# One ring for all row gathers, six rows gathered ahead of each stage, and reordered attention and adding stages

**Profile.** How to read it: one execution, slowest core, us unless ns; L and a number is a source line. 1 busy time by engine, 2 the same in 40 slices (tenths; PEclk the granted TensorE clock), 3 DMA queues, 4 the chain that set the end, 5 groups by cost and what they waited for, 6 DMA issues and landing times. The chain is left out here.

```text
span 4875.6 us, 30472 instructions
## 1 busy us (share of the span) xinstructions
PE 2345.5 (48%) x8870; PEld 1413.8 (29%) x8870; DVE 2974.1 (61%) x3609; ACT 933.1 (19%) x1345; POOL 3540.1 (73%) x3150
## 2 busy tenths in 40 slices
PE   7810155666477770000342223047766477775652
PEld 3400033433344440000342223012222244443331
DVE  8865066665677764666632222046666599997774
ACT  0011011111244441111000000024444111111110
POOL 8777676662777726777488888877775677777777
PEclk9955555555699995555555555568888678877776
DMA  1034234332244432222122222245543111111100
GB/s 27 10 120 143 36 87 89 82 84 63 88 145 146 145 138 74 64 78 65 32 5 5 5 5 5 5 115 159 156 151 123 32 29 29 31 27 30 27 25 9
DMA packets 348967, 327.80 MB, mean 67 GB/s; under 512 B 223275, under 2 KB 295862, under 8 KB 347596
## 3 DMA queue, kind: packets, MB, share of 16 engines
q1 hardware_dynamic: 85600, 236.67, 13.6%
q0 software_dynamic: 144256, 45.62, 9.8%
q10 hardware_dynamic: 118944, 43.56, 3.7%
HBM read 170.38 MB, written 156.58 MB: 67 GB/s over the span
## 5 line engine op out<-in xcount | busy, mean ns | idle before, releaser
L1353 POOL DMA_INDIRECT sum_table<-e_add_rows,e_add_idx x392 | 654.5, 1670 | 174.8 <-issue 118.3
L534 POOL DMA_INDIRECT d_ring<-g_table,pos x392 | 390.9, 997 | 217.4 <-issue 124.1
L534 POOL DMA_INDIRECT c_ring<-x_table,pos x392 | 397.7, 1015 | 202.5 <-issue 125.6
L534 POOL DMA_INDIRECT b_ring<-h_table,src x392 | 406.3, 1036 | 177.3 <-issue 114.7
L534 POOL DMA_INDIRECT g_ring<-x_table,pos x392 | 410.9, 1048 | 169.7 <-issue 119.1
L344 POOL DMA_INDIRECT x_dst<-in_x,dst x392 | 432.9, 1104 | 129.0 <-issue 129.0
L1889 PE MATMUL g_pX<-w,g_h_T 128*128 128x512 f32 x784 | 440.2, 712 | 173.8 <-DVEq L1746 173.8
L534 POOL DMA_INDIRECT f_ring<-con_table,pos x392 | 417.6, 1065 | 133.4 <-issue 126.5
L1709 POOL DMA_INDIRECT out_x<-g_out_rows,end_index x392 | 425.8, 1086 | 119.5 <-issue 119.5
L1618 PE MATMUL f_pH<-f_T,w2in 128*128 128x448 f32 x672 | 316.8, 617 | 274.2 <-DVE f_T L1510 274.2
L1400 PE MATMUL e_pS<-e_values,e_equal 128*128 128x17 f32 x784 | 168.6, 374 | 416.3 <-DVEq L1373 416.3
(11 more groups left out here) (342 smaller groups left out, 5248.3 us busy)
## 6 DMA issues: line engine op xcount, KB each, us to landing
f_sums<-sum_table ACTq DMA_DIRECT2D x126, 238.0 KB
sum_table<-c_zero SPq DMA_DIRECT2D x39, 715.0 KB, 5.3
g_table<-c_g SPq DMA_DIRECT2D x42, 448.0 KB, 2.4
h_table<-a_xp SPq DMA_DIRECT2D x28, 560.0 KB, 3.5
a_x<-in_x SPq DMA_DIRECT2D x28, 448.0 KB, 6.0
b_h_node<-h_table ACTq DMA_DIRECT2D x28, 448.0 KB, 4.6
b_x_node<-in_x SPq DMA_DIRECT2D x28, 448.0 KB, 3.5
x_table<-b_x_node SPq DMA_DIRECT2D x28, 448.0 KB, 2.5
```

The costliest lines, as they stand in the source:

```text
L534: pool.indirect_dma_start(out=ring[:, t, :], out_offset=None, in_=table, in_offset=bass.IndirectOffsetOnAxis(ap=idx[:, c * C + t:c * C + t ...
L1353: pool.indirect_dma_start(out=g.sums[b], out_offset=bass.IndirectOffsetOnAxis(ap=aidx[:, c % 2, t:t + 1], axis=0), in_=add[:, c % 2, t, :] ...
```

**Timings so far.**

| | us |
|---|---|
| median of 3 runs (lowest to highest) | 4888.4 (4885.79 to 4892.55) |
| the profiled execution | 4877.32 |
| its span in the trace | 4875.6 |

**Reference program.**

```python
h = relu(layernorm(x)); x = x + gat(h)        # e = leaky_relu(a_src[src] + a_dst[dst]); softmax over dst; sum of alpha * h[src]
h = relu(layernorm(x)); x = x + sage2(h)      # two times: mean over dst of h[src], @ W_l + h @ W_r
h = relu(layernorm(x)); x = x + conical(h)    # segment_sum over both directions of 16 features, / degree, two dense layers
h = relu(layernorm(x)); x = x + relational(h) # basis weights by edge type, tanh attention, sum over dst
```

**Modification.**

- One ring `g.ring` for all stages, and their semaphores `g.rows` last over the stages. Each of a, b, c and f ends on POOL with waits for the stage's stores (and for the ring) and the first six (`AHEAD`) gathers of the next stage's chunk 0; the next stage starts chunk 0 at the seventh.
- POOL gathers the whole chunk 0 of f at the head of e, then runs an `iota` that DVE waits for (`powers`), and the first six of f's chunk 1 after e's last scatter.
- a: `hot_high` compares with `highs`, in PSUM, in place of a slice of `wide`; two temporaries share older space.
- b: DVE's second `add_x1("n", ...)` moves from behind `less_max` to behind the next chunk's `dst_scores`. PE's `turn` and `turn_back` stand side by side, the three `project`s lie elsewhere.
- e: `eqb` and `rank` are gone. A lane's power of two is an 18th column of the summed values; a lane is the first of its equals if the sum isn't over twice its own power. `eq` has two buffers.

```diff
@@ stage_tables
+        highs = w.bank[:, Norm.USED:Norm.USED + HIGH]
@@ pool
                     in_offset=bass.IndirectOffsetOnAxis(ap=g.dstI[:, t:t + 1], axis=0)).then_inc(rows, 16)
+            pool.wait_ge(src_here, 16)
+            for b in range(2):
+                pool.wait_ge(xp_stored[b], 16 * (NC // 2))
+            gather_rows(pool, g.XP, ring_of(g, XW)[:, 0], g.srcI, 0, g.rows["b"][0], hi=AHEAD)
             pool.wait_ge(rows, 16 * ET)
@@ hot_high
-                                        bc_tile(wide[:, 0:HIGH], C), ALU.is_equal)
+                                        bc_tile(highs, C), ALU.is_equal)
@@ gather_rows
+AHEAD = 6
-def gather_rows(pool, table, ring, idx, c, sem):
-    for t in range(C):
+def gather_rows(pool, table, ring, idx, c, sem, lo=0, hi=C):
+    for t in range(lo, hi):
@@ stage_attention, pool
-                gather_rows(pool, g.XP, ring[:, c % 2], g.srcI, c, rows[c % 2])
+                gather_rows(pool, g.XP, ring[:, c % 2], g.srcI, c, rows[c % 2], lo=0 if c else AHEAD)
+            pool.wait_ge(ring_free, EC - 1)
+            pool.wait_ge(pos_kept, EC)
+            pool.wait_ge(edges_stored, 16 * EC)
+            for b in range(2):
+                pool.wait_ge(xn_stored[b], 16 * (NC // 2))
+            gather_rows(pool, g.T1, ring_of(g, F)[:, 0], g.posI, 0, g.rows["c"][0], hi=AHEAD)
@@ stage_attention, vector
-                add_x1("n", 2 * c + 1)
-                if more:
                     w.finish(dve, n, hd[:, 1 - c % 2])
                     dve.drain()
                 values(c)
                 if more:
                     dst_scores(c + 1)
+                add_x1("n", 2 * c + 1)
                 sums(c)
@@ stage_attention, tensor (the new loop whole)
+            quads("n", 0)
+            project("n", 0)
+            quads("n", 1)
+            for c in range(EC):
+                more = c + 1 < EC
+                if c:
+                    quads("e", c - 1)
+                mx.turn(pe, c, most[:, C - 1:C])
+                mx.turn_back(pe, c)
+                project("n", 2 * c + 1)
+                pe.wait_ge(cum_ready, c + 1)
+                if c:
+                    pe.wait_ge(kept, c)
+                nc.tensor.matmul(prow, cum[:, C - 1:C].to_broadcast([P, K1]), g.ident[:], start=True, stop=True).then_inc(cum_rowed, 1)
+                if c:
+                    project("e", c - 1)
+                if more:
+                    quads("n", 2 * c + 2)
+                pe.wait_ge(kept, c + 1)
+                nm.turn(pe, c, run[:, :, C - 1])
+                nm.turn_back(pe, c)
+                if more:
+                    project("n", 2 * c + 2)
+                    quads("n", 2 * c + 3)
@@ stage_sage_first, pool (stage_third_layer ends in the same way, with e_stored, n_stored and T3)
+            pool.wait_ge(ring_free, EC - 1)
+            for b in range(2):
+                pool.wait_ge(g_stored[b], 16 * ((EC + NC) // 2))
+            gather_rows(pool, g.TG, ring[:, 0], g.posI, 0, g.rows["d"][0], hi=AHEAD)
@@ stage_symmetric, pool
+            gather_rows(pool, g.T2, ring_of(g, CON)[:, 0], g.posI, 0, g.rows["f"][0])
+            nc.gpsimd.iota(power_i[:], pattern=[[0, 1]], base=(127 + 63) << 23, channel_multiplier=-(1 << 23)).then_inc(powers, 1)
             for c in range(EC):
...
+            gather_rows(pool, g.T2, ring_of(g, CON)[:, 1], g.posI, 1, g.rows["f"][1], hi=AHEAD)
             wait_added(pool, EC - 1)
@@ stage_symmetric, vector
             nc.vector.memset(val[:], 1.0)
+            dve.wait_ge(powers, 1)
+            nc.vector.tensor_copy(power[:], power_i[:].bitcast(f32))
+            dve.drain()
+            nc.vector.tensor_scalar(twice[:], power[:], 2.0, None, ALU.mult)
+            for a in range(2):
+                nc.vector.tensor_copy(val[:, a, :, CW], power[:, 0:1].to_broadcast([P, C]))
...
-                nc.vector.tensor_tensor(eqb[:], eq[:], bc_tile(g.before[:], C), ALU.mult)
...
-                nc.vector.tensor_reduce(rank[:], eqb[:], AX.X, ALU.add)
-                nc.vector.scalar_tensor_tensor(out=shift[:], in0=rank[:], scalar=0.0, in1=shift[:], op0=ALU.is_equal, op1=ALU.mult)
+                dve.wait_ge(summed, c + 1)
+                nc.vector.tensor_scalar(first[:], sums[:, :, CW], twice[:, 0:1], None, ALU.is_le)
+                dve.drain().then_inc(sums_read, 1)
+                nc.vector.tensor_tensor(shift[:], first[:], shift[:], ALU.mult)
@@ stage_symmetric, tensor and scalar
+                    pe.wait_ge(sums_read, c)
+                act.wait_ge(sums_read, c + 1)
@@ stage_third_layer, pool
-            for c in range(EC):
+            for c in range(1, EC):
...
+                gather_rows(pool, g.T2, ring[:, c % 2], g.posI, c, rows[c % 2], lo=AHEAD if c == 1 else 0)
```

More of the change, by code:

```diff
@@ L372, in edge_flags @@
                 dve.drain()
+                nc.vector.memset(edge0, 1.0)
                 nc.vector.tensor_copy(g.same0[:], g.same[:])
@@ L547, in stage_attention @@
         w = g.norm
-        ring = sb("ring", [P, 2, C, XW])
+        ring = ring_of(g, XW)
         hd, prod, z = sb("h_dst", [P, 2, C, F]), sb("prod", [P, C, F]), sb("z", [P, C, F])
@@ L1227, in _ @@
                     pool.wait_ge(ring_free, c - 1)
-                gather_rows(pool, g.TG, ring[:, c % 2], g.posI, c, rows[c % 2])
+                gather_rows(pool, g.TG, ring[:, c % 2], g.posI, c, rows[c % 2], lo=0 if c else AHEAD)
         @block.vector
@@ L1322, in stage_symmetric @@
         SW = lambda name: g.lasting(f"e_{name}")
-        eq, eqb = sb("equal", [P, C, P]), sb("equal_before", [P, C, P])
-        val, add = sb("values", [P, 2, C, CW]), sb("add_rows", [P, 2, C, CW])
+        eq = sb("equal", [P, 2, C, P])
+        val, add = sb("values", [P, 2, C, CW + 1]), sb("add_rows", [P, 2, C, CW])
+        power_i, power, twice = sb("power_i", [P, 1], i32), sb("power", [P, 1]), sb("twice_power", [P, 1])
         aidx = sb("add_idx", [P, 2, C], i32)
-        rank, shift = sb("rank", [P, C]), sb("shift", [P, C])
+        first, shift = sb("first", [P, C]), sb("shift", [P, C])
         pB = ctx.enter_context(nc.psum_tensor("e_pB", [P, C * P], f32))
         pS = ctx.enter_context(nc.psum_tensor("e_pS", [P, 512], f32))
-        val_ready, spread, eq_ready, summed, add_ready, idx_ready = (
-            S(x) for x in ("val_ready", "spread", "eq_ready", "summed", "add_ready", "idx_ready"))
+        sums = pS[:, 0:C * (CW + 1)].rearrange("p (t w) -> p t w", w=CW + 1)
+        powers, val_ready, spread, eq_ready, summed, sums_read, add_ready, idx_ready = (
+            S(x) for x in ("powers", "val_ready", "spread", "eq_ready", "summed", "sums_read", "add_ready", "idx_ready"))
         R = len(g.sums)
@@ L1442, in stage_third_layer @@
         cr = Carry(nc, ctx, g, "f_sum", CON, pm[0:CON, 0:P], pm[:, P:P + CON])
-        rows = [SW(f"rows{b}") for b in range(2)]
+        rows = g.rows["f"]
         here, n_here, n_stored = ([S(f"{x}{b}") for b in range(2)] for x in ("here", "n_here", "n_stored"))
@@ L1478, in _ @@
         def _(pool):
-            for c in range(EC):
+            for c in range(1, EC):
                 if c > 1:
                     pool.wait_ge(ring_free, c - 1)
-                gather_rows(pool, g.T2, ring[:, c % 2], g.posI, c, rows[c % 2])
+                gather_rows(pool, g.T2, ring[:, c % 2], g.posI, c, rows[c % 2], lo=AHEAD if c == 1 else 0)
+            pool.wait_ge(ring_free, EC - 1)
+            pool.wait_ge(e_stored, 16 * EC)
+            for b in range(2):
+                pool.wait_ge(n_stored[b], 32 * (NC // 2))
+            gather_rows(pool, g.T3, ring_of(g, F)[:, 0], g.posI, 0, g.rows["g"][0], hi=AHEAD)
         @block.vector
@@ L1716, in _ @@
                     pool.wait_ge(ring_free, c - 1)
-                gather_rows(pool, g.T3, ring[:, c % 2], g.posI, c, rows[c % 2])
+                gather_rows(pool, g.T3, ring[:, c % 2], g.posI, c, rows[c % 2], lo=0 if c else AHEAD)
                 if c > 2:
@@ L1943, in build @@
         g.norm = Norm(nc, g)
+        g.ring = sb("ring", [P, 2, C * XW])
+        g.rows = {stage: [g.lasting(f"{stage}_rows{a}") for a in range(2)] for stage in "bcdfg"}
         with ExitStack() as early:
```

57 lines of the change are left out of this document (21 added, 36 removed).

**Forecast.** POOL was taken to bound a, d, e and g, b its own loop, c and f their own pace; terms -78 -2 -34 -42 +33 +10 -1 +6 -10 -6 sum to -124 us from 4888: 4764, range 4738 to 4812.

**After the run.** The edit saved 2.5% of the run time.

| | before | changed |
|---|---|---|
| median, us | 4890.5 (4885.8 to 4892.9, 4 runs) | 4767.3 (4762.5 to 4776.5, 4 runs) |
| the profiled execution | 4877.3 | 4776.5 |
| its span | 4875.6 | 4774.8 |

The ratio of changed to before is 0.9752, with a 95% interval from 0.9735 to 0.9768: 123 us less, where the prediction was 4764 with a range from 4738 to 4812. The two profiled executions differ by only 101 us. The one of before lies some 13 under its median and the one of the changed kernel 9 over its own, so a stage by stage comparison of these two alone leaves 22 us unexplained.

A forecast was written before the change was run, and what follows sets the result against it.

The forecast's parts named there:

- b, the loop: Stage b: both DVE waits for small transposes go, POOL becomes the bound at 37.7 us a chunk, -78 us.
- a, hot_high: Stage a: with one operand in PSUM, gathers beside `hot_high` take 0.94 us instead of 3.42, -34 us.
- e, eqb: Stage e: removing `eqb` ends the stalls of 12 to 13 scatters, 3.3 us each, -42 us.
- Rival 6: Stage e: `eqb`'s stall moves to the comparison `eq`, and the change frees nothing there; 4806 us, chance 0.03.
- e, the head: Start of e: 28 gathers run first and the `iota` DVE waits for stands behind them, +33 us.
- Ends of stages: POOL's DRAIN and gathers ahead: b to c, c to d +5 each; a to b -1; e to f +6; f to g -6.
- Rival 4: Gathering ahead gains 7.5 us each at b to c and c to d; 4739 us, chance 0.03.
- f's own pace: Stage f: its wait of 9.7 us goes, -10; the other 24 gathers saved gain nothing, f running at its own pace.
- Rival 1: Stage b: PE's clock rises, making three projections in the tail shorter, -10 more; 4754 us, chance 0.12.
- Rival 3: Stage b: one of DVE's waits stays, 39.6 us a chunk; 4789 us, chance 0.10.
- rival 5: Stage b: PE's chain becomes longer than the old loop, making the kernel slower; 4898 us, chance 0.02.
- Rival 2: Stage a: the stall of `hot_high` stays, from its other operand or f16 output; 4798 us, chance 0.08.

The follow-up runs named there:

- its own kernel: Kernel before with only hot_high's second operand moved to PSUM (`highs` in `norm_bank`): 4856.3 us, ratio 0.9937.
- half of b's edit: Kernel before with only PE's new order in stage b, DVE's program left as it was: 4814.4 us, ratio 0.984.

**Experiments: what held the scatters up.**

Two kernels take the changed one and put a DVE instruction of `eqb`'s size back into e, where DVE has time to spare in all chunks but the first. Its result isn't used. They differ in the second operand alone.

```diff
                 nc.vector.tensor_scalar(first[:], sums[:, :, CW], twice[:, 0:1], None, ALU.is_le)
+                nc.vector.tensor_tensor(eq[:, 1 - a], eq[:, a], bc_tile(g.before[:], C), ALU.mult)
```

and in the other one

```diff
+                nc.vector.tensor_tensor(eq[:, 1 - a], eq[:, a], bc_tile(pS[:, 0:P], C), ALU.mult)
```

> Changed kernel with one more DVE instruction in each chunk of e: the product of eq with the constant matrix, both in SBUF, as eqb was, written into the other half of eq and not used; it stands in DVE's idle time (a chunk of scatters lasts 52 us). If the stall of eqb came from an instruction of DVE with both inputs in SBUF, the scatters beside it take 5 us again, and e is 39 to 46 us longer (13 or 14 hits, and 3.9 in chunk 0): near 4810. Rival (eqb's removal shortened e by less work or a shorter chain): no more than the 3.9 us of chunk 0, 4771.

> The same extra instruction with the same shape, count and place, but its second input is the sums' PSUM bank. If both inputs in SBUF are what holds POOL up: the scatters stay at 1.56 us, only the 3.9 us of chunk 0 show, near 4771. Rival (any DVE instruction of 3.9 us beside the scatters holds them up): near 4810, as with SBUF.

Measured: 4813.8 us with the operand in SBUF (ratio to before 0.9841, 0.9824 to 0.9857), 4769.6 with it in PSUM (0.9753, 0.9737 to 0.977). Timelines, SBUF first:

```profile
2434.57 1.55 POOL L1380 DMA_INDIRECT sum_table<-e_add_rows,e_add_idx  x1 [0.31 <-issue]
...
2435.59 3.88 DVE L1409 TENSOR_TENSOR e_equal<-e_equal,before 128x3584 f32<-128x3584 f32 x1
2436.43 4.47 POOL L1380 DMA_INDIRECT sum_table<-e_add_rows,e_add_idx  x1 [0.30 <-issue]
```

```profile
2422.52 3.88 DVE L1409 TENSOR_TENSOR e_equal<-e_equal,e_pS 128x3584 f32<-128x3584 f32 x1
2423.35 1.55 POOL L1380 DMA_INDIRECT sum_table<-e_add_rows,e_add_idx  x1 [0.31 <-issue]
2425.26 1.55 POOL L1380 DMA_INDIRECT sum_table<-e_add_rows,e_add_idx  x1 [0.36 <-issue]
```

Same shape, same 3.88 us, same place: 44 us apart. Against the changed kernel's 4767.3 the instruction costs 46.5 us with both operands in SBUF and 2.3 with one in PSUM. With both operands in SBUF the scatter ends 1.43 us behind DVE's end (2440.90 against 2439.47), about as if it had begun there, since an ordinary one takes 1.55. It is the operand and not the length or the DVE time that POOL pays for. The Trainium skill, "SBUF — State Buffer" (Who interferes with whom), says that a DVE instruction with two SBUF inputs contends with a GpSimd instruction that reads SBUF, and that the second to come is blocked. Both traces agree where POOL comes second: the scatter at 2436.43 is held up, and the one at 2423.35, beside an instruction with one SBUF input, is not. That DVE would be held up where it comes second they don't show: its instruction at 2435.59 began while a scatter ran (2434.57 to 2436.12), and took 3.88 us all the same. A cheap remedy follows that the change itself used only in a: one operand in PSUM, and the instruction may stay.

**Experiments: the head of e and the ends of stages.**

**The iota first.**

```diff
-            gather_rows(pool, g.T2, ring_of(g, CON)[:, 0], g.posI, 0, g.rows["f"][0])
             nc.gpsimd.iota(power_i[:], pattern=[[0, 1]], base=(127 + 63) << 23, channel_multiplier=-(1 << 23)).then_inc(powers, 1)
+            gather_rows(pool, g.T2, ring_of(g, CON)[:, 0], g.posI, 0, g.rows["f"][0])
```

> Changed kernel with the iota in e ahead of the 28 gathers. If e's head is long because the iota stands behind the gathers: the first scatter starts when the gathers end, 35.5 us after e's start in place of 56.1, -20.5 us, near 4747. Rival (the chunk 0 chain from the 28 gathers' end is what counts, whatever the iota does): 4767.

Measured: 4742.0 us, ratio 0.9693 (0.9677 to 0.9709), 25 less than the changed kernel where 20.5 were expected. The traces give 20 of them to the head; the other 5 lie within what the runs scatter. The timelines of e's head, changed kernel first. e starts at 2296.7 there.

```profile
2331.95 0.15 POOL L1372 IOTA e_power_i<- 128x1 int32 x1
2352.68 1.63 POOL L1380 DMA_INDIRECT sum_table<-e_add_rows,e_add_idx  x1 [20.59 <-ACT e_add_rows L1442]
```

```profile
2299.39 0.13 POOL L1371 IOTA e_power_i<- 128x1 int32 x1 [31.96 <-POOLq L1199]
2300.04 0.96 POOL L547 DMA_INDIRECT ring<-con_table,pos  x1 [0.52 <-issue]
...
2334.24 0.95 POOL L547 DMA_INDIRECT ring<-con_table,pos  x1 [0.30 <-issue]
2335.49 1.63 POOL L1380 DMA_INDIRECT sum_table<-e_add_rows,e_add_idx  x1 [0.30 <-issue]
```

In the changed kernel POOL is idle for 20.59 us between an `iota` of 0.15 us and the first scatter, because DVE, PE and ACT could only begin their chain at 2332. With the `iota` first that chain runs beside the gathers, and the first scatter follows the last gather at once: 36.1 us after e's start in place of 56.0.

**No gathers ahead of c and d.** The six gathers and the waits ahead of them are removed at the ends of b and c, and c and d gather all 28 of chunk 0.

```diff
-            pool.wait_ge(ring_free, EC - 1)
...
-            gather_rows(pool, g.T1, ring_of(g, F)[:, 0], g.posI, 0, g.rows["c"][0], hi=AHEAD)
```

> Changed kernel without the gathers ahead of c and d and the waits for them. Forecast's terms, and 6.1 and 5.6 us by the trace of the changed kernel: -10 to -12 us, near 4756. Rival (gathering ahead gains 7.5 us at each, and the loss in the trace has another cause): +15, near 4782.

Measured: 4763.5 us, ratio 0.9738 (0.9722 to 0.9755), only 4 less than the changed kernel, within what the runs scatter. The rival's +15 is out; whether it is 4 or 11 this run alone can't tell. In the traces the heads of c and d come 5.7 and some 5 us earlier, by the second table above.

**The waits without the gathers.** Only the six gathers are left out, the waits for the stores stay.

> Changed kernel with the waits for the stores left at the ends of b and c, but without the six gathers behind them; c and d gather all 28. Tells what makes the DRAIN cost. Theory (the end of POOL's queue costs its 4.3 us whenever it comes after the last wait, gathers or not): c and d still get their first rows 4 to 5 us later than without the waits, the DRAIN starts when the last store has landed and ends 4.3 us later; time as the changed kernel's, 4765. Rival (the DRAIN waits for the gathers in flight): with none in flight it is over in under 1 us, and the time is that of the kernel without waits, 4756.

Measured: 4766.3 us, as the changed kernel measured beside it (4766.9), but also within the scatter of the 4763.5 without the waits; the medians alone don't decide. The DRAIN of POOL at the end of b (ns, start), first with the six gathers (changed kernel), then with the waits only:

```profile
L556 POOLq DRAIN  x1: 10264/10264/10264, 1118.9 to 1118.9; - x1
```

```profile
L556 POOLq DRAIN  x1: 4622/4622/4622, 1119.6 to 1119.6; - x1
```

With nothing in flight the DRAIN still takes 4.62 us. With the gathers it begins earlier in the record and ends 5.1 us behind the last one (1129.1 against 1123.06 + 0.94 = 1124.0). The rival, a DRAIN that waits for the gathers in flight, is out as the main cost: what costs is that POOL reaches the end of its queue after the last store instead of long before it. By the second table above the waits alone move the first reads of c and d 4.7 and some 5 us back, and the six gathers only 1.0 and 0.4 more. The start of c in the changed kernel:

```profile
1123.06 0.94 POOL L547 DMA_INDIRECT ring<-x_table,pos  x1 [0.30 <-issue]
1130.31 0.94 POOL L547 DMA_INDIRECT ring<-x_table,pos  x1 [6.30 <-issue]
```

The gap of 6.30 between the sixth and the seventh gather is the price, where the other gaps are 0.30. The end of f is cheaper. The last of the six gathers ahead of g and the DRAIN behind them, in the changed kernel:

```profile
3689.89 0.94 POOL L547 DMA_INDIRECT ring<-x_table,pos  x1 [0.30 <-issue]
3694.54 0.94 POOL L547 DMA_INDIRECT ring<-x_table,pos  x1 [3.71 <-POOLq L1457]
```

```profile
L1457 POOLq DRAIN  x1: 9238/9238/9238, 3684.4 to 3684.4; - x1
```

It ends at 3693.7, only 2.8 us behind the last gather; why it is shorter there stays open.

**The changed kernel again,** beside the last three.

> The changed kernel itself once more, as the partner of the three beside it. All theories: the first measurement, 4767 us. In its trace f's readers tell whether f's slower pace (531 us from first to last in the first trace, 517 before) belongs to the change: if so again near 530; if it is scatter from execution to execution, anything from 514 to 531, as in kernels whose f is unchanged.

Measured: 4766.9 us, ratio 0.9755 (0.9735 to 0.9775). f's readers take 526.1 us, between the 517 and the 531 of the first two traces, so one more trace doesn't tell whether the slower pace belongs to the change.

**Both repairs.**

> Changed kernel with the iota ahead of the 28 gathers in e, and without the gathers ahead of c and d. If the two terms are right and add up: 4767 - 20 - 11 = 4736. If gathering ahead of c and d costs nothing, as the medians of the kernel without it (4763) allow, 4767 - 25 = 4742 or more.

Measured: 4738.5 us (4719.7 to 4747.4), ratio 0.9674 (0.9649 to 0.9699). The median is where the terms put it, but the runs spread over 28 us, so this one doesn't decide between 4736 and 4742 either.

**What the terms single out.** The kernel with b's order, `hot_high` in PSUM, the `iota` first and no gathers in e, gathers ahead only at a to b and f to g.

> What the terms single out: b's order, hot_high in PSUM, e's power of two with the iota first, and gathers ahead only at a to b and f to g. Against the kernel with the iota first and none ahead of c and d: e's first scatter 9 us earlier (27 us after e's start in place of 36), e to f 6 earlier, f's first rows 10 to 11 later: 4 to 5 us less, near 4731. Rival (e hides the 28 gathers, f's wait at its head costs more than the head of e): 4740 or more.

Measured: 4729.3 us (4719.9 to 4730.7), ratio 0.967 (0.965 to 0.9689). Each of its five runs is under each of the five of the changed kernel beside it (4765.8 to 4776.0), by 37.6 us in the medians. It is faster than both kernels, and as forecast (4731); its rival's 4740 is out. Its 9 us under the kernel with both repairs lie within that kernel's spread. In the traces the head of e is 13.2 us shorter than there (23.5 against 36.7) and f's first read comes 4.9 later (44.0 against 39.1). f's reader waits again at its head, and the first scatter comes 23.5 us after e's start, as in the kernel before:

```profile
  DMA ring<-con_table,pos: 13.0, 2
```

```profile
2276.05 0.13 POOL L1361 IOTA e_power_i<- 128x1 int32 x1 [31.97 <-POOLq L1189]
...
2299.57 1.63 POOL L1369 DMA_INDIRECT sum_table<-e_add_rows,e_add_idx  x1 [23.39 <-ACT e_add_rows L1430]
```

So the `powers` column costs nothing by itself, where 3 us had been allowed for it.

**Why the prediction was right, step by step.**

- **b, the loop: right in kind, the term 4 us too large.** The waits went, POOL became the bound, PE's chain stayed under it. Chunks take 37.8 us, as forecast. Of the 5.4 us by which the 13 intervals of the changed kernel's trace (495.5) exceed 13 x 37.7, some 4 are two pauses of POOL that the pitch from before didn't contain:

```profile
840.78 0.94 POOL L547 DMA_INDIRECT ring<-h_table,src  x1 [0.30 <-issue]
844.10 0.94 POOL L547 DMA_INDIRECT ring<-h_table,src  x1 [2.38 <-issue]
```

  and once more 154 us later, four chunks or 112 indirect DMAs apart. In the trace of before, c, d and f have such pauses (2.01, 1.95 and 2.05 us), b none, so the mean gap of 0.31 taken from there left them out. That POOL's waits in b had covered them is likely, but not shown.
- **b, the tail: right,** -3 for -2. From b's last read to c's first it takes 82.4 and 82.6 us with the old order and 79.4 to 79.6 with the new one, in kernels without the waits. By c's end this can't be seen: c's own loop takes from 561.9 to 566.6 us in kernels that leave it alone.
- **a, hot_high: right,** -34.0 in the traces, -33 by its own kernel.
- **e, eqb: right,** -43.5. A scatter costs 1563 ns, as predicted (1.56), and the pair with the extra instruction shows the mechanism. Rival 6, the stall moving to `eq`, is out: `eq` still takes 3.89 us in the changed kernel, and the mean of the scatters leaves no room for 14 stalls.
- **e, the head: right,** +32.6 against +33. It was the largest cost of the change and the cheapest to avoid.
- **Ends of stages: right in mechanism.** c's and d's first reads come 5.7 and some 5 us later, as forecast. At the last items of c and d 5.6 and 1.8 are left, within the scatter of these parts, and 4 in all by the medians of the kernels without them. Rival 4 (a gain of 7.5 at each) is out. a to b, e to f and f to g came within 2 us; f to g gained 7.8 for 6, and its DRAIN ends 2.8 us behind the last gather where the sum had 4.6.
- **f's own pace: the step that failed,** put at 0. f's first read comes 4.8 us earlier, but by f's last read 6.8 are given back. In the kernels with f's rows gathered in e, the first of the 13 intervals is 42.4 us on average (40.9 to 45.0, 9 traces), otherwise 39.8 (38.5 to 42.1, 5 traces): once DVE no longer waits 9.7 us for its rows, it meets the other engines' work that this wait had covered. The row for that is DVE's wait in the same iteration, where the same instruction waited 0.31 before, here in the changed kernel:

```profile
3128.30 0.41 DVE L215 TENSOR_TENSOR_SCAN f_sum_row<-preall,f_pm 16x128 f32<-16x128 f32 x1 [2.46 <-PE f_pm L195]
```

  It waits for a small transpose that stands behind two groups of matmuls in PE's queue, and makes up 2.15 us of the 3.0 by which the interval is longer in this pair of traces (42.97 against 39.95). The prediction asked what would be late next in b, but not at f's head. That f loses more than scatter is not certain, since the two forms' ranges overlap (513.8 to 527.6 and 524.6 to 530.9). The other 4 us lie in the remaining intervals, which scatter as much in unchanged code (39.5 to 40.8 on average) as in changed (40.2 to 40.7), and stay open.
- **Rival 1,** a higher clock in b, is out. The granted clock of stage b was 0.53, 0.52 before, and 0.50 in the chunk shown, where PE's 27.12 us fill 72%, and 0.51 in the tail (1073.8 to 1120.0), so the tail's projections stayed at the low level (in rows 5 the 1.16 us are those at 2.4 GHz and the 2.08 us those at 1.2). By the rule of the Trainium skill, "TensorE: Matmul & The Clock Gate" (What's actually happening), that the prediction cites, the clock could have risen; here it did not, and no run tells why. **Rival 3,** one of b's waits stays, is out by the waits above, **rival 5** by the 37.8 us of a chunk. **Rival 2** is out by 0.94 beside `hot_high`.

That the median of -123 and the prediction of -124 agree to 1 us is luck. The traces sum to -119: b gave 4 us less than predicted, the part up to c's last product cost 3 more and f took 7, while the part up to d's last read cost 3 less and the scatters, e to f and f to g gave 1.5, 1 and 2 more. The large terms (b, `hot_high`, `eqb`, the head of e) each came within 4 us.

**What to carry to other kernels.**

Gathering ahead across a stage's end pays only for rows that the next stage waits for and that POOL would not issue later at the same price; ask where the wait moves, and what else stands behind those gathers in POOL's queue (here an `iota` of 0.15 us, worth 20 us). Where a stage is bound by one engine, every other engine's wait that holds it up is worth its length until that engine's pace is reached, and not a microsecond more: half of b's edit was enough. Look for DVE instructions with both operands in SBUF beside indirect DMAs, and move one operand to PSUM before removing the instruction.

**What had not been expected.**

- POOL's DRAIN at the end of a stage has no one price. The prediction took 4.6 us behind the last gather, from b, and 4.25 with nothing in flight, from e. The changed kernel has 4.9 at the end of a, 5.1 at the end of b and 2.8 at the end of f, and the kernel with the waits alone 4.62 with nothing in flight.
- In POOL's stream of gathers a gap of 1.9 to 2.6 us in place of 0.30 comes back, mostly 112 gathers apart. What it is stays open.
- Unchanged code scatters by 10 us in a (566.4 to 576.5) and 14 in f (513.8 to 527.6) between executions, and much of it cancels in the sum.
- An extra DVE instruction of 3.9 us in each of 14 chunks costs 46.5 us or 2.3, by the place of one operand.
